# Keys and queries kept so that the 16 heads x 8 tokens of a score matmul lie together in SBUF

**Profiler page.** How to read it: one execution, slowest core, us unless ns; L and a number is a source line. 1 busy time by engine, 2 the same in 40 slices (tenths; PEclk the granted TensorE clock), 3 DMA queues, 4 the chain that set the end, 5 groups by cost and what they waited for, 6 DMA issues and landing times.

```text
span 3265.2 us, 50611 instructions; the slowest of 8 cores (3238.0 to 3265.2 us)
## 1 busy us (share of the span) xinstructions
PE 2945.1 (90%) x17106; PEld 1629.3 (50%) x17106; DVE 1843.3 (56%) x3112; ACT 1022.4 (31%) x1885; POOL 160.5 (5%) x292
## 2 busy tenths in 40 slices
PE   3677777788868999988999999999999999999998
PEld 1444444444545676755576744444444444444443
DVE  0556565566644656556666645555555555555553
ACT  0444344444522233332233322222222222222221
POOL 0100000000100000000000000000000000000000
PEclk9888888888988999999999999999999999999999
DMA  9454545464765565665676671222222222222221
GB/s 223 108 118 113 130 113 139 104 142 96 145 190 184 184 203 188 197 186 165 191 217 199 207 225 46 59 55 57 59 59 59 59 59 59 59 59 59 59 52 46
DMA packets 500007, 397.31 MB, mean 122 GB/s; under 512 B 353060, under 2 KB 398244, under 8 KB 498472
## 3 DMA queue, kind: packets, MB, share of 16 engines
q1 hardware_dynamic: 489768, 368.89, 40.9%
q0 software_dynamic: 9984, 25.17, 5.0%
HBM read 280.70 MB, written 83.90 MB: 112 GB/s over the span
## 4 chain that ended last, share of the span: by engine, by line
PE 68%; DMA 9%; DVE 7%; SPq 6%; issue 5%; ACT 2%; POOL 1%; DVEq 0%; ACTq 0%; POOLq 0%
PE P L995 14%; PE P L974 13%; PE P L981 13%; PE P L916 10%; PE P L828 8%; PE P L810 2%; PE P L860 2%; SPq L434 2%; DMA prep<-gT 2%; PE P L871 2%; DMA wm<-wmod 1%; DMA x2r<-scr_x 1%; DMA prep<-dT 1%; DMA scr_x<-hb 1%; SPq L494 1%
## 5 line engine op out<-in xcount | busy, mean ns | idle before, releaser
L974 PE MATMUL P<-Gw,xqT 128*128 128x512 fp8e4 x2048 | 485.5, 380 | 7.1 <-DMA xqT<-xq 5.4
L981 PE MATMUL P<-Uw,xqT 128*128 128x512 fp8e4 x2048 | 484.1, 379 | 0.0
L916 PE MATMUL P<-PJ,hid 128*128 128x512 bf16 x2048 | 462.5, 386 | 20.5 <-ACT hid L1677 20.5
L995 PE MATMUL P<-Dw,pT 128*128 128x512 fp8e4 x2048 | 450.1, 381 | 6.1 <-DMA pT<-pqb 6.1
L1708 ACT ACTIVATE sg<-P,gs 128x512 f32<-128x512 f32 x256 | 176.0, 688 | 826.9 <-PE P L974 744.2
L1496 DVE TENSOR_TENSOR pbuf<-sg,P 128x512 f32<-128x512 f32 x256 | 175.2, 684 | 288.8 <-PE P L981 285.4
L916 PEld LDWEIGHTS P<-PJ,hid 128*128 128x128 bf16 x2048 | 201.1, 99 | 263.6 <-issue 39.0
L1677 ACT ACTIVATE hid<-P,fcb_s 128x256 bf16<-128x256 f32 x512 | 209.9, 476 | 375.4 <-PE P L828 363.5
L995 PEld LDWEIGHTS P<-Dw,pT 128*128 128x128 bf16 x2048 | 201.0, 98 | 250.3 <-issue 10.5
L974 PEld LDWEIGHTS P<-Gw,xqT 128*128 128x128 bf16 x2048 | 200.5, 98 | 250.3 <-issue 10.2
L981 PEld LDWEIGHTS P<-Uw,xqT 128*128 128x128 bf16 x2048 | 200.5, 98 | 242.2 <-issue 1.0
(11 more groups left out here) (121 smaller groups left out, 3039.8 us busy)
## 6 DMA issues: line engine op xcount, KB each, us to landing
prep<-gT SPq DMA_DIRECT2D x128, 256.0 KB, 3.8
prep<-uT SPq DMA_DIRECT2D x128, 256.0 KB, 3.7
prep<-dT SPq DMA_DIRECT2D x128, 256.0 KB, 3.7
xr<-x SPq DMA_DIRECT2D x32, 512.0 KB, 4.8
scr_x<-hb SPq DMA_DIRECT2D x32, 512.0 KB, 4.5
x2r<-scr_x SPq DMA_DIRECT2D x32, 512.0 KB, 6.7
xp<-x SPq DMA_DIRECT2D x32, 512.0 KB, 6.6
scr_x<-xp SPq DMA_DIRECT2D x32, 512.0 KB, 4.5
```

The costliest lines, as they stand in the source:

```text
L916: mm = t.matmul(out=bank[:], lhsT=hid[:, (kc + 16) % 32, 128 * j:128 * (j + 1)], rhs=PJ[:, kc, 512 * n:512 * (n + 1)], start=(kc == first) ...
L974: mm = t.matmul(out=GB[n % 2][:], lhsT=xqT[i % 2][:, kc, :], rhs=Gw[:, kc, 512 * n:512 * (n + 1)], start=(kc == 0), stop=(kc == KC - 1))
L981: mm = t.matmul(out=UB[n % 2][:], lhsT=xqT[i % 2][:, kc, :], rhs=Uw[:, kc, 512 * n:512 * (n + 1)], start=(kc == 0), stop=(kc == KC - 1))
L995: mm = t.matmul(out=bank[:], lhsT=pT[:, kc, :], rhs=Dw[:, kc, 512 * n:512 * (n + 1)], start=(kc == 0), stop=(kc == 31))
```

**Old kernel.**

| what | value |
|---|---|
| profiled execution, its own time / its span | 3266.72 us / 3265.2 us |
| PE, VectorE, ScalarE busy over the whole span | 90%, 56%, 31% |
| share of the chain that ended last: PE, DMA, VectorE, SyncE queue, issue | 68%, 9%, 7%, 6%, 5% |
| a chunk of the first stage (issue of the first `hb` store, 547.86 to 602.43 us) | 54.6 us |
| busy in 550 to 620 us: PE, VectorE, ScalarE (of 70 us) | 49.23, 38.25, 24.84 us |
| share of the 16 DMA engines in 605 to 610, 610 to 615, 630 to 635 us | 1.09, 1.01, 0.00 |
| packets on the hardware queue, 300 to 900 us | 134044 |

**Reference program.**

```
h = layernorm(x) * (1 + ca) + sa
xn = layernorm(h);  q, k = elu(xn Wq + bq) + 1, elu(xn Wk + bk) + 1;  v = xn Wv + bv   # 16 heads of 64
kv   = einsum('bhnd,bhne->bnde', k, v)          # summed over the HEADS h of one token n
qkv  = einsum('bhnd,bnde->bhne', q, kv)
qk   = einsum('bhnd,bnd->bhn', q, k.sum(axis=1))
attn = qkv / qk[..., None];   x2 = h + attn Wo + bo
x1 = x + ga * (x2 + gelu(layernorm(x2) fc + fcb) proj + pb)
out = x1 + gb * bitlinear_ffn(layernorm(x1) * (1 + cb) + sb)      # ternary weights, quantized activations
```

**Patch.**

`Kst`/`Qst` become [128, half, g, f, t] (g = 16 groups of 8 tokens, f = 8 feature blocks, t = 8 tokens). ScalarE reads the bank in order (t, g) and writes `Eb`/`Rb` in order (g, t); VectorE's `elu` is split into two instructions of 256 columns that write runs of 8 elements; `head_split` writes runs of 64 elements (128 bytes) where it wrote 128 (256 bytes); a score matmul reads 128 adjacent columns. Heads are then ordered by parity first, so V is written in that order, and `amid` reads adjacent heads of `amidB`.

```diff
-    Kst = at("Kst", 68, [128, 8, CX], BF16)
-    Qst = at("Qst", 72, [128, 8, CX], BF16)
+    Kst = at("Kst", 68, [128, 2, 16, 8, 8], BF16)
+    Qst = at("Qst", 72, [128, 2, 16, 8, 8], BF16)
...
                         s.dma_start(out=dst[64 * th:64 * th + 64, :].rearrange(
-                            "d (f r t) -> d f r t", r=2, t=128)[:, :, par, :],
-                            in_=st[64 * par:64 * par + 64, :, 128 * th:128 * th + 128]
-                        ).then_inc(done, 16)
+                            "d (g r x) -> d g r x", r=2, x=64)[:, :, par, :],
+                            in_=st[64 * par:64 * par + 64, th, :, :, :].rearrange(
+                                "d g f t -> d g (f t)")).then_inc(done, 16)
...
-                                        in_=amidB[64 * th:64 * th + 64, par::2, :]
+                                        in_=amidB[64 * th:64 * th + 64, 8 * par:8 * par + 8, :]
...
-                                      lhsT=Kd[64 * th:64 * th + 64, g::16],
-                                      rhs=Qd[64 * th:64 * th + 64, g::16],
+                                      lhsT=Kd[64 * th:64 * th + 64, 128 * g:128 * (g + 1)],
+                                      rhs=Qd[64 * th:64 * th + 64, 128 * g:128 * (g + 1)],
...
-                v.tensor_tensor(out=Vst[j][:, 512 * n:512 * (n + 1)],
-                                in0=XB[xidx[("v", c, i)] % 3][:],
-                                in1=vb[:, 512 * n:512 * (n + 1)], op=ALU.add).then_inc(v_out, 1)
+                v.tensor_tensor(out=Vst[j][:, :].rearrange("p (r f e) -> p f r e", r=2, e=64)[
+                                    :, 4 * n:4 * n + 4, :, :],
+                                in0=XB[xidx[("v", c, i)] % 3][:, :].rearrange(
+                                    "p (f r e) -> p f r e", r=2, e=64),
+                                in1=vb[:, 512 * n:512 * (n + 1)].rearrange(
+                                    "p (f r e) -> p f r e", r=2, e=64),
+                                op=ALU.add).then_inc(v_out, 1)
...
-                v.scalar_tensor_tensor(
-                    out=st[:, kk:kk + 2, :].rearrange("p a t -> p (a t)"),
-                    in0=Eb[U % 2][:], scalar=1.0, in1=Rb[U % 2][:],
-                    op0=ALU.min, op1=ALU.add).then_inc(kq_out, 1)
+                for half in range(2):
+                    hs = slice(CX * half, CX * half + CX)
+                    v.scalar_tensor_tensor(
+                        out=st[:, :, :, kk + half, :].rearrange("p h g t -> p (h g) t"),
+                        in0=Eb[U % 2][:, hs].rearrange("p (g t) -> p g t", t=8),
+                        scalar=1.0, in1=Rb[U % 2][:, hs].rearrange("p (g t) -> p g t", t=8),
+                        op0=ALU.min, op1=ALU.add).then_inc(kq_out, 1)
...
-                    a.activation(out=Eb[U % 2][:, hs], in_=bank[:, hs], func=AF.Exp,
-                                 bias=bt[:, fb:fb + 1])
-                    a.activation(out=Rb[U % 2][:, hs], in_=bank[:, hs], func=AF.Relu,
-                                 bias=bt[:, fb:fb + 1]).then_inc(kq_act, 1)
+                    src = bank[:, hs].rearrange("p (h t g) -> p h t g", h=2, t=8)
+                    eo, ro = [b[:, hs].rearrange("p (h g t) -> p h t g", h=2, t=8)
+                              for b in (Eb[U % 2], Rb[U % 2])]
+                    a.activation(out=eo, in_=src, func=AF.Exp, bias=bt[:, fb:fb + 1])
+                    a.activation(out=ro, in_=src, func=AF.Relu, bias=bt[:, fb:fb + 1]
+                                 ).then_inc(kq_act, 1)
```

More of the change, by code:

```diff
@@ L474, in _ @@
                 if c < NX:
-                    s.wait_ge(kq_out, 8 * c + 4)
+                    s.wait_ge(kq_out, 16 * c + 8)
                     if c > 0:
@@ L484, in _ @@
                         fcb_load(3)
-                    s.wait_ge(kq_out, 8 * c + 8)
+                    s.wait_ge(kq_out, 16 * c + 16)
                     head_split(Qd, Qst, qd_in)
@@ L1615, in exp_relu @@
                 if U >= 2:
-                    a.wait_ge(kq_out, U - 1)
+                    a.wait_ge(kq_out, 2 * U - 2)
                 a.wait_ge(kq_mm, 16 * c + 2 * k + 2)
```

**Effect.** New time over old: 1.0241, so slower.

The changed kernel takes 3344.36 us (median of 4 runs) where the kernel before takes 3266.16 us beside it: a ratio of 1.0241, with a 95% interval of 1.0218 to 1.0264. It is slower by about 78 us. (The ratios here compare undisturbed runs only, so a median can lie above what its ratio says.)

What follows compares the result with a forecast made beforehand. No engine was taken as full: the first stage's chain through SyncE queue, hb store landing, VectorE and short TensorE stretches set the time. 3268 - 19 + 32 + 5 gave about 3286 us, 8 times in 10 between 3235 and 3365.

Steps and rivals of the forecast that it cites:

- The step that failed: First stage, ScalarE's strided writes of exp and relu: taken as free, ScalarE being busy for a third of the stage.
- The gain of 19 us: First-stage score matmuls reading adjacent columns: about 1.2 us per chunk saved on the chain, 19 us in all.
- The cost of 32 us: Kd and Qd transfers in 128-byte runs: longer burst at each chunk's end, half on the chain, 32 us in all.
- The lower of the two bounds on a packet: Extra DMA packets: about 4 ns each from a V store's later landing; its whole landing gave at most 30 ns.
- the middle of 1 to 7.6 us per chunk: Growth of the DMA burst at a chunk's end: 4 us taken, half put on the chain before the hb store lands.
- The 5 us of the split `elu`: VectorE's elu in two instructions: 0.1 us more per 689 ns instruction, three per chunk mattering, 5 us in all.
- The total: Whole kernel: about 3286 us, within 2% of the kernel before (chance 0.60).
- The strong rival: Short runs at full chain price, 7 us, and VectorE's scattered writes, 1 us per chunk: 3375 us; slower by over 2%: 0.30.

**Why the prediction was wrong.**

The main cause, outright: ScalarE's exp and relu write their results into SBUF as single elements at steps of 16 and 32 bytes, and that takes 1386 and 973 ns on average for 475. These writes alone, put into the kernel before, made it 2.44% slower (3350 us); the changed kernel without them took 0.9999 of the time before. The change itself came to 3344 us, 2.41% slower.

- **The step that failed: "ScalarE's strided writes I take as free, since it is busy for a third of the stage."** It is wrong twice. The writes are not free: 231 us more of ScalarE's time in 16 chunks, 14.4 us per chunk, 1.8 us for each of the 8 K/Q banks of a chunk. And a share of busy time does not say that an engine has room: at the end of a chunk exp and relu stand in front of `xnT` (ScalarE's copy of the next chunk's transposed input out of PSUM), which TensorE's next transposes wait for: 50.6 us from 100 to 900 us, for 27.6 us. They stand in front of VectorE's writes to `Qst`, too: VectorE stood idle ahead of these for 156.6 us, for 96.6 us before (0 to 1250 us). The chain of the kernel before already went through exp, relu and `xnT` at this place, so the wait could have been seen; the price of the writes could not, as no row of before shows ScalarE writing at a step, and the honest course would have been a term with a wide bound. About a third of ScalarE's extra time, 78 of 231 us, reached the end: 4.9 us per chunk on the mean, as much as 2.7 of the 8 banks, and 24.9 us of it in the first three chunks. Part of it shows as a lower clock behind the longer waits: with the writes put into the kernel before, the same matmuls kept TensorE busy for 2969.9 us instead of 2945.1 us, at a granted clock of 0.85 for 0.89 (100 to 900 us). How much of the 78 us each of these paths carries was not separated.
- **The gain of 19 us** (score matmuls with adjacent columns): the mechanism was right, since the stride did cost it (busy time 73.8 us before, 27.8 us with adjacent columns alone). The step to the end was wrong. With that part alone the kernel took 0.9995 of the time before, 0.9979 to 1.0012. Of the 46.0 us given back, about half was seen again as a wait for VectorE's masks (37.1 to 60.7 us), and 20.8 us as longer times of the other matmuls, at a granted clock of 0.86 for 0.89 (100 to 900 us). That the lower clock made them longer fits, but no run set it apart. That a piece of a chain gets shorter does not mean that the chain does, when the next step waits for an engine with an order of its own.
- **The cost of 32 us** (128-byte runs): not seen. A `Kd` transfer lands in 3.4 us, as it did, with twice the packets. With ScalarE's writes plain, the kernel with short runs, split `elu` and cheap scores took 0.9999, the kernel before with cheap scores alone 0.9995; by the intervals some 7 us could hide between the two, but not 32. The lower of the two bounds on a packet (4 ns, from a V store with four times the packets of a `Kd` transfer, which lands 0.4 us later) was the better one; the middle of 1 to 7.6 us per chunk, half of it on the chain, was not in the rows. The Trainium skill, "DMA: Bandwidth & Descriptors", section "Why small descriptors are slow (HBM only)", says that transfers from SBUF to SBUF are spared the penalty of small descriptors; the landing times here agree.
- **The 5 us of the split `elu`**: small, as said (0.75 us for two halves against 0.69), and not to be seen in the total.
- **The total**, 3286 us: a gain and a cost that both came to nothing as far as the runs can tell, and a loss that was put at zero. That 3344 us lies inside the stated range, 3235 to 3365 us, is luck: the range was drawn around other terms. The strong rival, 3375 us, was on the right side for the wrong reason: it blamed the short runs and VectorE.

**What to carry to other kernels.**

When a layout is changed so that a reader finds its operands together, the scatter moves to a writer: price that writer by its own instruction, at its new step and element size, before counting the reader's gain. On ScalarE put the scatter on the read of PSUM rather than on the write to SBUF: in this kernel exp and relu took 474 ns each with the regrouping there, and 1386 and 973 ns with it on the write. An engine that is idle for two thirds of a stage can still set its end, if what the next part waits for stands behind the slower instructions in its program order. And a gain counted in busy time of one engine can go into its waits and its clock.

**What the hardware showed that was not expected.**

- The two-byte writes are recorded as much longer than the four-byte ones (1386 for 973 ns) although their step is the smaller. Most of that is overlap: the exp's record runs some 0.5 us into the relu behind it. By the starts the exp costs (0.87 - 0.36) us / 256 = 2.0 ns more per element at 16 bytes, the relu (0.76 - 0.36) us / 256 = 1.6 ns at 32 bytes. Whether element size or step makes the rest of the difference was not tried, and since the two always alternate, how the time is shared between them is open.
- ScalarE read PSUM at a step of 64 bytes with no loss (474 ns for 475).
- A score matmul with both operands at a step of 32 bytes took 420 ns, with adjacent columns 233. The Trainium skill, "Advanced Engine Details and Errata", section "SBUF Cachelines", states that accesses of which each falls on another 16-byte line are penalized. The matmuls and ScalarE's writes agree with that; the page gives no size for it, and both of ScalarE's steps put each element on another line, so it does not tell the two apart.
- VectorE wrote runs of 8 elements, 128 bytes apart, with no loss that the rows show beyond the second instruction's start: 421 ns for half of a 689 ns instruction, the two halves together about 0.75 us.
